# Two groups of a recurrence run half a step apart, and tile operations stand at other places between its parts

## The chip, the cores and the metric

The kernel runs on one core of a Trainium2 chip. Its engines each run a program of their own, in order: PE (TensorE, matrix products), DVE (VectorE), ACT (ScalarE), POOL (GpSimd) and SP (SyncE, which issues the DMAs). They meet through semaphores. The metric is the device time of one execution in microseconds (us), the median of several runs.

## What is computed

The reference is an audio tower, all in float32. A frame transform turns 64 x 20000 samples into 158 frames of 128 values for each of 64 time steps, and after a normalisation an attention layer without softmax over positions follows, and a mixture-of-experts feed-forward. What matters here is the second recurrence of the attention, which can't be taken in parallel over time, since its query comes from its own last output:

```
def rec_step(carry, inp):
    R, h = carry
    zt, kt, vt, bt = inp
    qh = softmax(h)
    v_old = einsum('bhij,bhj->bhi', R, kt)
    R = R + (bt * (vt - v_old))[..., :, None] * kt[..., None, :]
    h = zt + einsum('bhij,bhj->bhi', R, qh)
    return (R, h), h
```

It has 64 steps for each of 158 frames and 8 heads; R is 64 x 64.

## The kernel before, in words

**Tiles.** 80 tiles of two frames each are worked off one after the other (`tiles_and_recurrence`). For each tile TensorE projects, forms Gram matrices and solves a triangular system by repeated squaring (`round_`, `finish_x`), each product being copied out of its accumulator by ACT before the next can use it. The results (keys rk, updates u, z and the states s before steps 32, 40, 48 and 56) go to scratch memory.

**The recurrence** (class `Recurrence`) takes 16 tiles' chains at once, as two groups of 128 chains, one chain a partition. There are five such pairs of groups: those of pairs 0 to 3 run beside the next 16 tiles each, the last beside the first 16 batches of the feed-forward stage. Each step t of a group has four parts. KEY: products of the keys with the exponential of h (`expo`). SCORE: DVE sums them to scores. VALUE: products of updates and scores, DVE's `inverse` of the exponential's sum, and ACT's `last_columns`. STATE: DVE's long sum over all columns (L312) and its maximum (L316), then ACT's `next_state`: shift (L371), exponential (L374), new h (L378).

Up to step 31 the products run over all earlier steps. From step 32 (the state form) POOL multiplies in the KEY part a small tail product (L283) and then 60 of 64 columns of a state matrix (L285), ACT the other 4; the sum then runs over 66 to 73 columns. POOL has no VALUE part there. A step waits on its own group's step before through `expo`.

**The order** is fixed in each engine's program. `PARTS` lists all parts of a pair of groups in one order for all engines; the parts have weights (`part_weight`, 2.3 each from step 32), and a tile k of 16 takes the parts whose summed weight falls into its share (`position`). In the `body` of each engine, `recur(x, k, a, b)` emits the parts between the fractions a and b of the tile, and between these calls stand the tile's own operations. Tile 0 of 16 takes the first 8 steps, the other 15 equal shares of the rest of the weight, 911.8 in all. In the feed-forward stage `beside_batch` cuts the same list into 16 batches: ACT takes parts after each gelu (L1611), DVE after each expert's accumulate (L1686), POOL in two pieces around a power. SP stores outputs and loads states after each eighth step (`end_octaves`), counted by `steps_done` at group 1's STATE.

The list before:

```
PARTS = [(kind, t, g) for t in range(S) for kind in (KEY, SCORE, VALUE, STATE) for g in range(2)]
```

Of the kernel before, what the change touches and what calls it, by code (L numbers as in the profile page):

```python
# [47 lines left out]
PARTS = [(kind, t, g) for t in range(S) for kind in (KEY, SCORE, VALUE, STATE) for g in range(2)]  # L48
# [355 lines left out]
def tiles_and_recurrence(nc, recurrence, frames_d, mdct_d, wslow_d, gamma_d, beta_d, masks_d, res_d, rk_d, u_d, z_d,  # L404
# [7 lines left out]
    with ExitStack() as ctx:  # L412
# [497 lines left out]
        def _(dve):  # L910
# [109 lines left out]
            def body(i, rest, ln, x, k):  # L1020

                recur(x, k, 0.00, 0.12)
                if rest is not None:
                    rates(rest)
                recur(x, k, 0.12, 0.14)
                if rest is not None:
                    shift(rest, 0)
                recur(x, k, 0.14, 0.18)
# [11 lines left out]
                recur(x, k, 0.36, 0.38)  # L1040
                if rest is not None:
                    sums(rest, 1)
                recur(x, k, 0.38, 0.42)
                if rest is not None:
                    sums(rest, 2)
                recur(x, k, 0.42, 0.46)
                if rest is not None:
                    scale_values(rest, 1)
                recur(x, k, 0.46, 0.50)
# [15 lines left out]
                recur(x, k, 0.86, 0.88)  # L1065
                if rest is not None:
                    mask_strict_grams(rest, 1)
                recur(x, k, 0.88, 0.92)
                if rest is not None:
                    mask_strict_grams(rest, 2)  # L1070
                recur(x, k, 0.92, 0.95)
                if rest is not None:
                    mask_strict_grams(rest, 3)
                recur(x, k, 0.95, 1.00)
# [4 lines left out]
        def _(act):  # L1079
# [110 lines left out]
            def body(i, rest, ln, x, k):  # L1190
                copy_first(i, 0)
                recur(x, k, 0.000, 0.023)
                copy_first(i, 1)
                recur(x, k, 0.023, 0.047)
                copy_first(i, 2)
                recur(x, k, 0.047, 0.070)
                copy_first(i, 3)
                recur(x, k, 0.070, 0.093)
                if rest is not None:
                    exp_rates(rest)  # L1200
                recur(x, k, 0.093, 0.117)
                if rest is not None:
                    exp_rows(rest, 0)
                recur(x, k, 0.117, 0.140)
# [11 lines left out]
                recur(x, k, 0.620, 0.646)  # L1216
# [630 lines left out]
```

How the kernel before makes its waits and increments, by code:

```python
    def load(self, sp, x):  # L213
        if not (isinstance(x, int) and x == 0):
            for g in range(2):
                sp.wait_ge(self.sum_ok[g], S * x)
                sp.sem_inc(self.held, 1)
                sp.wait_ge(self.h_out[g], 16 * OCTAVES * x)
                sp.sem_inc(self.held, 1)
        self.load_steps(sp, x, 0, HEAD_STEPS)
        if not (isinstance(x, int) and x == PAIRS - 1):
            self.load_rest(sp, x)
# [21 lines left out]
    def end_octave(self, sp, x, m):  # L245
        rows = slice(OCTAVE * (m % RESIDENT), OCTAVE * (m % RESIDENT + 1))
        for g in range(2):
            sp.wait_ge(self.h_ok[g], S * x + OCTAVE * (m + 1))
            sp.sem_inc(self.held, 1)
            sp.dma_start(self.chains(self.h_d, x, g, OCTAVE * m, OCTAVE),
                         self.Z[g][:, rows, :].rearrange("p t d -> p (t d)")).then_inc(self.h_out[g], 16)
            n = m + 2 - RESIDENT
            if 1 <= n < len(LEVELS):
                self.load_state(sp, x, g, n)
            if 2 <= n < len(LEVELS):
                self.load_tail(sp, x, g, n)
        if m < RESIDENT:
            for g in range(2):
                sp.wait_ge(self.h_out[g], 16 * (OCTAVES * x + m + 1))
                sp.sem_inc(self.held, 1)
                sp.dma_start(self.Z[g][:, rows, :].rearrange("p t d -> p (t d)"),
                             self.chains(self.z_d, x, g, OCTAVE * (m + RESIDENT), OCTAVE))\
                    .then_inc(self.octave_in[g][m], 16)
```

## Time and profile before

| what | value |
|---|---|
| median of 3 runs | 8094.71 us (8083.46 to 8098.73) |
| profiled execution | 8081.61 us, span 8079.8 us |
| busy, share of the span | PE 75%, PEld 66%, DVE 54%, ACT 57%, POOL 51% |
| mean granted TensorE clock | 0.856 |
| chain that ended last | PE 11%, of it ffn_dn 5% and ffn_up 5% |

The span is the time from the first to the last instruction of the profiled execution. PEld is TensorE's weight load, which overlaps its products. The granted clock is a share of full speed, 2.4 GHz. A row of the grouped views has the line of the code, engine, operation, output and inputs, shapes and count, then the busy time in us, the mean of one in ns, and the idle time of the engine just before these instructions with what ended it. The chain that ended last follows only the feed-forward stage in detail, so the stages before it are read by stretches.

### The profile page before, as it was taken

The numbers are of one execution on the slowest core, as the hardware profiler recorded it, in microseconds if no ns is written. First come the engines' busy times: TensorE is split into PE (matmuls) and PEld (weight loads), VectorE is DVE, ScalarE is ACT, GpSimd is POOL, SyncE is SP. The second block draws the span as 40 slices with busy tenths as digits, with TensorE's granted clock in tenths as the row PEclk, the third lists the DMA queues.
The fourth block names the chain that finished last, engine by engine and source line by source line (L and its number), as shares of the span: only waits on it lengthen the run. The fifth ranks groups of instructions, "written<-read, shape, count | busy, mean of one in ns | idle before, by whom it ended". The sixth has DMA issues, their size and how long they took to land. (4 is left out here: it accounts for less than half of the span.)

```text
span 8079.8 us, 271556 instructions
## 1 busy us (share of the span) xinstructions
PE 6099.3 (75%) x110960; PEld 5314.3 (66%) x110960; DVE 4380.2 (54%) x8175; ACT 4626.6 (57%) x12582; POOL 4108.8 (51%) x1564
## 2 busy tenths in 40 slices
PE   8988777777677777687776787776566666699999
PEld 6777666666566666676666666665455555588888
DVE  2222466566566666566666666665566556622222
ACT  4444566555565555565555565555676766544444
POOL 0000187676487777387767387776366655400000
PEclk9999898788888888898888888887778777799999
DMA  2222322221322221322221322222201110000000
GB/s 47 41 48 47 104 47 62 61 59 37 97 47 62 63 57 35 104 49 59 59 63 29 105 47 62 55 63 56 95 18 35 40 38 14 12 19 16 19 16 13
DMA packets 778773, 404.05 MB, mean 50 GB/s; under 512 B 687242, under 2 KB 728468, under 8 KB 772116
## 3 DMA queue, kind: packets, MB, share of 16 engines
q1 hardware_dynamic: 777620, 387.35, 20.0%
q8 instruction: 885, 14.50, 0.7%
q14 instruction: 268, 2.20, 0.1%
HBM read 188.07 MB, written 178.19 MB: 45 GB/s over the span
## 5 line engine op out<-in xcount | busy, mean ns | idle before, releaser
L312 DVE TENSOR_REDUCE sums<-prod 128x64 f32<-128x4288 f32 (+31 forms) x640 | 1948.9, 3045 | 533.4 <-issue 280.7
L1557 PE MATMUL ffn_up<-ffn_x2T,ffn_w 128*128 128x256 f32 x3200 | 885.5, 417 | 374.7 <-ACT ffn_hid L1611 373.6
L285 POOL TENSOR_TENSOR prod<-KU,expo 128x3840 f32<-128x3840 f32 x160 | 1147.7, 7173 | 0.0
L285 POOL TENSOR_TENSOR prod<-SA,expo 128x3840 f32<-128x3840 f32 x160 | 1146.8, 7167 | 0.0
L759 PE MATMUL xps<-X,PQ 64*64 64x64 f32 x20480 | 942.6, 240 | 265.4 <-ACT PQ L1127 212.7
L759 PEld LDWEIGHTS xps<-X,PQ 64*64 64x64 f32 x20480 | 828.6, 153 | 364.0 <-issue 363.4
L1611 ACT ACTIVATE ffn_hid<-ffn_up,ffn_b 128x256 f32<-128x256 f32 x1600 | 692.8, 471 | 640.2 <-PE ffn_up L1557 632.0
L270 POOL TENSOR_TENSOR prod<-KU,expo 128x576 f32<-128x576 f32 (+11 forms) x240 | 708.8, 2966 | 529.8 <-ACT expo L374 528.8
L1568 PEld LDWEIGHTS ffn_dn<-ffn_w,ffn_hid 128*128 128x128 f32 x6400 | 905.6, 219 | 84.5 <-ACT ffn_hid L1611 42.9
L786 PE MATMUL ring<-PQ 64*64 64x64 f32 x20480 | 923.2, 232 | 45.3 <-ACT kqT L1112 20.6
L1568 PE MATMUL ffn_dn<-ffn_w,ffn_hid 128*128 128x128 f32 x6400 | 910.5, 303 | 46.2 <-ACT ffn_hid L1611 40.1
L1557 PEld LDWEIGHTS ffn_up<-ffn_x2T,ffn_w 128*128 128x128 f32 x3200 | 583.8, 203 | 543.3 <-ACT ffn_hid L1611 480.2
L782 PE MATMUL ring<-PQ 64*64 64x64 f32 x15360 | 678.0, 227 | 243.8 <-ACT PQ L1123 224.2
L283 POOL TENSOR_TENSOR tailprod<-tailKU,expo 128x64 f32<-128x64 f32 (+7 forms) x320 | 256.0, 800 | 1187.7 <-ACT expo L374 1187.7
L786 PEld LDWEIGHTS ring<-PQ 64*64 64x64 f32 x20480 | 812.9, 148 | 49.5 <-issue 49.4
L371 ACT ACTIVATE shift<-minus_max,einv 128x1 f32<-128x1 f32 x630 | 184.5, 293 | 1001.3 <-DVE minus_max L316 1000.2
L782 PEld LDWEIGHTS ring<-PQ 64*64 64x64 f32 x15360 | 586.3, 141 | 260.5 <-issue 259.6
L1123 ACT COPY PQ<-ring 128x512 f32<-128x512 f32 x960 | 551.3, 581 | 270.5 <-PE ring L786 270.2
L1267 POOL TENSOR_TENSOR soft<-expd,rowinv 128x512 f32<-128x512 f32 x240 | 250.9, 1054 | 891.6 <-DVE rowinv L971 891.6
L1686 DVE SCALAR_TENSOR_TENSOR ffn_acc<-ffn_dn,ffn_cw,ffn_acc 128x128 f32<-128x128 f32 x800 | 242.7, 345 | 837.1 <-PE ffn_dn L1568 836.6
L1134 ACT COPY X<-xps 128x512 f32<-128x512 f32 x960 | 557.2, 582 | 132.7 <-PE xps L759 128.1
L298 DVE TENSOR_REDUCE scores<-prod 128x1 f32<-128x64 f32 (+31 forms) x320 | 396.6, 1249 | 319.1 <-POOL prod L270 318.6
(126 smaller groups left out, 10739.3 us busy)
## 6 DMA issues: line engine op xcount, KB each, us to landing
s_scratch<-level SPq DMA_DIRECT2D x640, 128.0 KB, 2.8
SA<-s_scratch SPq DMA_DIRECT2D x20, 2048.0 KB, 14.2
KU<-s_scratch SPq DMA_DIRECT2D x20, 2048.0 KB, 9.8
rk_scratch<-soft SPq DMA_DIRECT2D x160, 128.0 KB, 2.7
rkrow<-soft SPq DMA_DIRECT2D x80, 256.0 KB, 2.4
u_scratch<-X SPq DMA_DIRECT2D x160, 128.0 KB, 2.7
z_scratch<-zrow SPq DMA_DIRECT2D x160, 128.0 KB, 2.7
h_scratch<-Z SPq DMA_DIRECT2D x80, 256.0 KB, 3.2
```

Of the source, the lines that this page charges most:

```text
L270: eng.tensor_tensor(self.key_rows(g, n), self.KU[g][:, 0, 0:n, :], self.expo[g][:].unsqueeze(1).to_broadcast([P, n, D]), ALU.mult).then_in ...
L285: pool.tensor_tensor(self.value_columns(g, t, m, D), self.state_of(g, t)[:, m:D, :], self.expo[g][:, m:D].unsqueeze(2).to_broadcast([P, D ...
L298: dve.tensor_reduce(self.scores[g][:, 0:n], self.tailprod[g][:, 0:n, :] if state_form(t) else self.key_rows(g, n), AX_X, ALU.add).then_inc ...
L312: dve.tensor_reduce(self.sums[g][:, t % 2, :], self.value_columns(g, t, 0, columns(t)).rearrange("p s d -> p d s"), AX_X, ALU.add).then_in ...
L759: return pe.matmul(xps[u // 2][w, h, :], Q[u][w, n, :], rhs, start=False, stop=last, skip_group_check=True)
L782: pe.matmul(bank[w, n * S:(n + 1) * S], Q[u][w, n, :], PW[u][w, n, :], start=True, stop=True)
L786: sq = pe.matmul(bank[w, (4 + n) * S:(5 + n) * S], PW[u][w, n, :], Q[u][w, n, :], start=True, stop=True)
L1123: act.copy(PQ[u][:].rearrange("p k n c -> p (k n c)"), ring[use % 3][:]).then_inc(ring_read, 1)
L1134: act.copy(X[s][:], xps[s][:]).then_inc(x_ok, 1)
L1557: pe.matmul(up[slot][:, 0:T], w1[:, e, f * P:(f + 1) * P], x2T[par][:], start=True, stop=True)\
L1568: last = pe.matmul(dn[e % 2][:, k * IN:(k + 1) * IN], hid[e % 2][:, f, k * P:(k + 1) * P], w2[:, e, f, :], start=(f == 0), stop=(f == FC - 1))
L1611: act.activation(hid[e % 2][:, f, :], up[n % 3][:, 0:T], ACT.Gelu, bias=b1[:, n:n + 1])\
```

## The change

From step 32 on, `PARTS` is in another order: group 1's STATE of the step before comes between group 0's KEY and SCORE, and group 0's STATE comes behind group 1's KEY. In a tile's `body` the fractions at which the tile's operations stand between the parts are others on DVE, ACT and POOL, and a few tile operations change places with each other: on DVE the key sums and the third shift, and the second causal mask and `norm1`; on ACT the third row exponential stands behind round 1 where it stood ahead of it, and the four `copy_level` have parts between them at wider distances; on POOL the third `normalise` and the first `rstd_of`. TensorE's and SP's programs and the feed-forward stage's code are as they were; the stage takes its parts from the new list.

```diff
-PARTS = [(kind, t, g) for t in range(S) for kind in (KEY, SCORE, VALUE, STATE) for g in range(2)]
+PARTS = [(kind, t, g) for t in range(STATE_FIRST) for kind in (KEY, SCORE, VALUE, STATE) for g in range(2)]
+for t in range(STATE_FIRST, S):
+    PARTS += [(KEY, t, 0)] + ([(STATE, t - 1, 1)] if t > STATE_FIRST else []) + [(SCORE, t, 0), (VALUE, t, 0),
+                                                                              (KEY, t, 1), (STATE, t, 0),
+                                                                              (SCORE, t, 1), (VALUE, t, 1)]
+PARTS += [(STATE, S - 1, 1)]
...
@@ DVE, body @@
-                recur(x, k, 0.18, 0.32)
+                recur(x, k, 0.160, 0.260)
+                if rest is not None:
+                    sums(rest, 0)
+                recur(x, k, 0.260, 0.300)
                 if rest is not None:
                     shift(rest, 2)
-                recur(x, k, 0.32, 0.34)
-                if rest is not None:
-                    sums(rest, 0)
-                recur(x, k, 0.34, 0.36)
+                recur(x, k, 0.300, 0.320)
+                if rest is not None:
+                    sums(rest, 1)
+                recur(x, k, 0.320, 0.340)
                 if rest is not None:
                     scale_values(rest, 0)
...
-                recur(x, k, 0.50, 0.58)
+                recur(x, k, 0.460, 0.520)
                 mask_causal_grams(i, 0)
-                recur(x, k, 0.58, 0.62)
+                recur(x, k, 0.520, 0.580)
+                mask_causal_grams(i, 1)
+                recur(x, k, 0.580, 0.600)
                 if ln is not None:
                     norm1(ln)
-                recur(x, k, 0.62, 0.68)
-                mask_causal_grams(i, 1)
-                recur(x, k, 0.68, 0.78)
+                recur(x, k, 0.600, 0.740)
                 if ln is not None:
                     norm2(ln)
-                recur(x, k, 0.78, 0.86)
+                recur(x, k, 0.740, 0.780)
                 if rest is not None:
                     mask_strict_grams(rest, 0)
...
@@ ACT, body @@
-                round_(i, 0, x, k, 0.140, 0.280)
+                recur(x, k, 0.100, 0.110)
+                round_(i, 0, x, k, 0.110, 0.230)
                 if rest is not None:
                     exp_rows(rest, 1)
-                recur(x, k, 0.280, 0.300)
+                recur(x, k, 0.230, 0.250)
+                round_(i, 1, x, k, 0.250, 0.360)
                 if rest is not None:
                     exp_rows(rest, 2)
-                recur(x, k, 0.300, 0.320)
-                round_(i, 1, x, k, 0.320, 0.460)
-                round_(i, 2, x, k, 0.460, 0.620)
+                recur(x, k, 0.360, 0.400)
+                round_(i, 2, x, k, 0.400, 0.520)
+                recur(x, k, 0.520, 0.550)
                 if rest is not None:
                     copy_turned(rest)
...
+                recur(x, k, 0.840, 0.860)
+                copy_z(i)
+                recur(x, k, 0.860, 0.890)
+                copy_level(i, 0)
+                recur(x, k, 0.890, 0.920)
+                copy_level(i, 1)
+                recur(x, k, 0.920, 0.950)
+                copy_level(i, 2)
                 recur(x, k, 0.950, 0.975)
-                copy_z(i)
-                for n in range(len(LEVELS)):
-                    recur(x, k, 0.975 + 0.005 * n, 0.980 + 0.005 * n)
-                    copy_level(i, n)
-                recur(x, k, 0.995, 1.000)
+                copy_level(i, 3)
+                recur(x, k, 0.975, 1.000)
...
@@ POOL, body @@
-                recur(x, k, 0.00, 0.49)
+                recur(x, k, 0.000, 0.380)
                 if rest is not None:
                     normalise(rest, 0)
-                recur(x, k, 0.49, 0.53)
+                recur(x, k, 0.380, 0.420)
                 if rest is not None:
                     normalise(rest, 1)
-                recur(x, k, 0.53, 0.56)
+                recur(x, k, 0.420, 0.480)
+                if rest is not None:
+                    normalise(rest, 2)
+                recur(x, k, 0.480, 0.540)
                 if ln is not None:
                     rstd_of(ln, 0)
...
```

## Rows read from the trace of the kernel before

**Rows 1.** The page: busy time of each engine, its share of the span, its instructions
```profile
PE 6099.3 (75%) x110960; PEld 5314.3 (66%) x110960; DVE 4380.2 (54%) x8175; ACT 4626.6 (57%) x12582; POOL 4108.8 (51%) x1564
```

**Rows 2.** Busy time by stretch: tiles alone, tiles beside, batches beside state-form steps (core 0)
```profile
core 0: us, PE busy (x) PEld busy (x) DVE busy (x) ACT busy (x) POOL busy (x), PEclk, DMA share, GB/s
100.00:850.00 750.00, 674.83 (x17492) 591.76 (x17490) 196.41 (x588) 351.06 (x686) 58.65 (x70) 0.95 0.26 46
2557.00:3265.00 708.00, 503.37 (x11287) 435.78 (x11287) 447.49 (x612) 406.01 (x1254) 495.97 (x162) 0.83 0.24 56
6175.00:7017.00 842.00, 527.85 (x2730) 446.49 (x2728) 544.53 (x770) 561.78 (x1418) 491.69 (x134) 0.76 0.08 24
```

**Rows 3.** Waits over the whole span: waited for, total us, times, longest
```profile
POOL tailprod L283 <- ACT expo L374: 1187.7, 156, 19.6
```

**Rows 4.** POOL groups, 2557 to 3265 us: busy, mean ns, idle before, its releaser
```profile
L285 POOL TENSOR_TENSOR prod<-KU,expo 128x3840 f32<-128x3840 f32 x32 | 229.9, 7183 | 0.0
L285 POOL TENSOR_TENSOR prod<-SA,expo 128x3840 f32<-128x3840 f32 x27 | 193.5, 7167 | 0.0
L283 POOL TENSOR_TENSOR tailprod<-tailKU,expo 128x256 f32<-128x256 f32 (+7 forms) x58 | 48.4, 835 | 199.0 <-ACT expo L374 199.0
```

**Rows 5.** DVE groups in the same stretch, same columns
```profile
L312 DVE TENSOR_REDUCE sums<-prod 128x64 f32<-128x4352 f32 (+7 forms) x60 | 287.6, 4793 | 72.6 <-issue 40.5 <-ACT prod L339 32.1
L980 DVE SCALAR_TENSOR_TENSOR PQ<-ab,rate,masks 128x64 f32<-128x64 f32 x144 | 29.8, 275 | 33.1 <-PE ab L707 33.1
...
L925 DVE TENSOR_SCALAR x<-ab,meanvar,rstd 128x128 f32<-128x128 f32 x9 | 3.7, 408 | 39.3 <-POOL rstd L1259 39.3
...
L942 DVE RECIPROCAL rate<-bexp 128x16 f32<-128x16 f32 x9 | 2.2, 250 | 43.7 <-ACT bexp L1100 43.7
L937 DVE TENSOR_SCALAR norm_shift<-meanvar,rstd 128x1 f32<-128x1 f32 x9 | 1.9, 208 | 20.5 <-POOL rstd L1259 20.5
```

**Rows 6.** ACT, the same stretch
```profile
L371 ACT ACTIVATE shift<-minus_max,einv 128x1 f32<-128x1 f32 x58 | 17.0, 294 | 158.1 <-DVE minus_max L316 158.1
```

**Rows 7.** Order of time around one pair of sums: start us, duration us, instruction
```profile
2879.10 5.02 DVE L312 TENSOR_REDUCE sums<-prod 128x64 f32<-128x4672 f32 x1 [11.01 <-issue]
...
2884.15 0.22 DVE L316 TENSOR_REDUCE minus_max<-sums 128x1 f32<-128x64 f32 x1
...
2884.29 5.01 DVE L312 TENSOR_REDUCE sums<-prod 128x64 f32<-128x4672 f32 x1
...
2884.73 0.44 ACT L374 ACTIVATE expo<-sums,shift,einv 128x64 f32<-128x64 f32 x1
...
2885.34 0.32 POOL L283 TENSOR_TENSOR tailprod<-tailKU,expo 128x64 f32<-128x64 f32 x1 [12.66 <-ACT expo L374]
```

**Rows 8.** POOL groups, 6175 to 7017 us, beside batches
```profile
L283 POOL TENSOR_TENSOR tailprod<-tailKU,expo 128x128 f32<-128x128 f32 (+7 forms) x62 | 50.3, 811 | 344.6 <-ACT expo L374 344.6
```

**Rows 9.** ACT groups, the same stretch
```profile
L374 ACT ACT_TABLE_LOAD x62 | 79.5, 1283 | 1.1
```

**Rows 10.** DVE groups, the same stretch
```profile
L1686 DVE SCALAR_TENSOR_TENSOR ffn_acc<-ffn_dn,ffn_cw,ffn_acc 128x128 f32<-128x128 f32 x200 | 60.7, 348 | 178.7 <-PE ffn_dn L1568 178.6
L1667 DVE TENSOR_SCALAR ffn_x<-ffn_acc,ffn_meanvar,ffn_rstd 128x128 f32<-128x128 f32 x20 | 30.3, 1717 | 0.0
...
L1735 DVE TENSOR_TENSOR ffn_prob<-ffn_lexp,ffn_linv 128x16 f32<-128x16 f32 x10 | 23.3, 2333 | 0.3
...
L1729 DVE TENSOR_TENSOR ffn_logit<-ffn_logit,ffn_lmax 128x16 f32<-128x16 f32 x10 | 21.5, 2150 | 0.3
```

**Rows 11.** Order of time while POOL runs a product beside the router
```profile
6901.73 4.82 DVE L1729 TENSOR_TENSOR ffn_logit<-ffn_logit,ffn_lmax 128x16 f32<-128x16 f32 x1
...
6907.31 7.04 POOL L285 TENSOR_TENSOR prod<-KU,expo 128x3840 f32<-128x3840 f32 x1
...
6907.64 6.62 DVE L1735 TENSOR_TENSOR ffn_prob<-ffn_lexp,ffn_linv 128x16 f32<-128x16 f32 x1
```

**Rows 12.** ACT, 100 to 850 us: one copy of this kind per tile
```profile
L1144 ACT COPY zrow<-ring 128x512 f32<-128x512 f32 x14 | 8.2, 586 | 21.3 <-PE ring L835 21.3
```

More of the change, by code:

```diff
@@ L1020, in body @@
             def body(i, rest, ln, x, k):
-                recur(x, k, 0.00, 0.12)
+                recur(x, k, 0.000, 0.100)
                 if rest is not None:
                     rates(rest)
-                recur(x, k, 0.12, 0.14)
+                recur(x, k, 0.100, 0.120)
                 if rest is not None:
                     shift(rest, 0)
-                recur(x, k, 0.14, 0.18)
+                recur(x, k, 0.120, 0.160)
                 if rest is not None:
                     shift(rest, 1)
-                recur(x, k, 0.18, 0.32)
+                recur(x, k, 0.160, 0.260)
@@ L1039, in body @@
                     scale_values(rest, 0)
-                recur(x, k, 0.36, 0.38)
-                if rest is not None:
-                    sums(rest, 1)
-                recur(x, k, 0.38, 0.42)
+                recur(x, k, 0.340, 0.420)
                 if rest is not None:
                     sums(rest, 2)
-                recur(x, k, 0.42, 0.46)
+                recur(x, k, 0.420, 0.440)
                 if rest is not None:
                     scale_values(rest, 1)
-                recur(x, k, 0.46, 0.50)
+                recur(x, k, 0.440, 0.460)
@@ L1059, in body @@
-                recur(x, k, 0.68, 0.78)
+                recur(x, k, 0.600, 0.740)
                 if ln is not None:
                     norm2(ln)
-                recur(x, k, 0.78, 0.86)
+                recur(x, k, 0.740, 0.780)
                 if rest is not None:
                     mask_strict_grams(rest, 0)
-                recur(x, k, 0.86, 0.88)
+                recur(x, k, 0.780, 0.800)
                 if rest is not None:
                     mask_strict_grams(rest, 1)
-                recur(x, k, 0.88, 0.92)
+                recur(x, k, 0.800, 0.840)
@@ L1069, in body @@
                 if rest is not None:
                     mask_strict_grams(rest, 2)
-                recur(x, k, 0.92, 0.95)
+                recur(x, k, 0.840, 0.880)
                 if rest is not None:
                     mask_strict_grams(rest, 3)
-                recur(x, k, 0.95, 1.00)
+                recur(x, k, 0.880, 1.000)
             schedule(dve, prologue, body, lambda x: None)
@@ L1190, in body @@
             def body(i, rest, ln, x, k):
+                recur(x, k, 0.000, 0.020)
                 copy_first(i, 0)
-                recur(x, k, 0.000, 0.023)
+                recur(x, k, 0.020, 0.035)
                 copy_first(i, 1)
-                recur(x, k, 0.023, 0.047)
+                recur(x, k, 0.035, 0.050)
                 copy_first(i, 2)
-                recur(x, k, 0.047, 0.070)
+                recur(x, k, 0.050, 0.065)
                 copy_first(i, 3)
-                recur(x, k, 0.070, 0.093)
+                recur(x, k, 0.065, 0.080)
@@ L1217, in body @@
                 copy_last(i, 0)
-                recur(x, k, 0.646, 0.671)
+                recur(x, k, 0.570, 0.585)
                 copy_x(i, 3, 0)
-                recur(x, k, 0.671, 0.697)
+                recur(x, k, 0.585, 0.600)
                 copy_last(i, 1)
-                recur(x, k, 0.697, 0.723)
+                recur(x, k, 0.600, 0.615)
                 copy_last(i, 2)
-                recur(x, k, 0.723, 0.749)
+                recur(x, k, 0.615, 0.630)
                 copy_x(i, 3, 1)
-                recur(x, k, 0.749, 0.774)
+                recur(x, k, 0.630, 0.645)
@@ L1227, in body @@
                 copy_last(i, 3)
-                recur(x, k, 0.774, 0.800)
+                recur(x, k, 0.645, 0.670)
                 copy_x(i, 4, 0)
-                recur(x, k, 0.800, 0.825)
+                recur(x, k, 0.670, 0.690)
                 copy_x(i, 4, 1)
-                recur(x, k, 0.825, 0.850)
+                recur(x, k, 0.690, 0.730)
                 copy_temp(i, 0)
-                recur(x, k, 0.850, 0.875)
+                recur(x, k, 0.730, 0.750)
                 copy_temp(i, 1)
-                recur(x, k, 0.875, 0.890)
+                recur(x, k, 0.750, 0.790)
@@ L1237, in body @@
                 if ln is not None:
                     norm2(ln)
-                recur(x, k, 0.890, 0.900)
+                recur(x, k, 0.790, 0.800)
                 if ln is not None:
                     scale_normedT(ln)
-                recur(x, k, 0.900, 0.925)
+                recur(x, k, 0.800, 0.820)
                 copy_x(i, 5, 0)
-                recur(x, k, 0.925, 0.950)
+                recur(x, k, 0.820, 0.840)
                 copy_x(i, 5, 1)
-                recur(x, k, 0.950, 0.975)
```

12 lines of the change are left out of this document (4 added, 8 removed).

## The prediction

> **What bounds the kernel now.** I read the page's busy line first: no engine is busy for more than 75% of the span [rows 1], so the time lies in waits between engines, and the stretches must be looked at singly. The busy times by stretch give three that matter [rows 2]. Tiles alone (100 to 850 us) are nearly full of TensorE work: 675 of 750 us at a granted clock of 0.95; 14 tiles in 750 us are 53.6 us a tile [rows 12]. Tiles beside steps in the state form (2557 to 3265 us) take 708 us for 9 tiles (L925 runs once a tile, x9 in [rows 5]), so 78.7 us a tile, and no engine is over 71%: PE 503, POOL 496, DVE 447, ACT 406. Feed-forward batches beside state-form steps (6175 to 7017 us) take 842 us with ACT at 562, DVE 545, PE 528 and POOL 492.
>
> In the table of waits POOL's small product of a step waited 1187.7 us for ACT's exponential, in 156 waits [rows 3]. In the tile stretch 59 large products ran, 29.5 steps in 708 us, 24.0 us a step; the tail products waited 199.0 us [rows 4]. POOL's work and these waits make 695 of the 708 us: POOL sets the pace there, and the waits are what can be won. Beside the batches 31 steps take 842 us (27.2 each), and POOL waits 344.6 us [rows 8]. That leaves 1187.7 - 344.6 = 843.1 us over the 4 x 32 steps beside tiles, 6.6 us a step, and 344.6 / 32 = 10.8 us a step beside batches.
>
> The order of time shows why. DVE sums group 0 for 5.0 us and then group 1 for 5.0 us; POOL, idle for 12.66 us, starts when group 0's exponential is there, 6.2 us after the first sum began (2879.10 to 2885.34), and then has both groups' products to run [rows 7]. Group 1's sum and exponential hide under group 0's product; group 0's hide under nothing, since both sums stand together in DVE's program behind both products.
>
> **The change part by part.** No operation is added or removed, and POOL's own order of state-form products is the same (K0, K1, K0, K1); tile operations that POOL runs move by a product at most.
>
> (1) *State and score parts.* Each engine now has group 1's STATE of step t-1 between group 0's KEY and SCORE, and group 0's STATE behind group 1's KEY. So group 0's sum can start when its own product ends, while POOL runs group 1's. A large product with its tail product is 471.8 / 59 = 8.0 us [rows 4]. The chain from the end of a product back to POOL is sum, maximum, shift, exponential: the 6.2 us of [rows 7] at the longest tail, about 6.0 at the mean sum of 4.79 [rows 5]. Cover 8.0 less chain 6.0 leaves 2.0 us a half step. Without delays all 1187.7 us would go; that is the bound of the gain. Its other bound is below nothing (rival D).
>
> (2) *What is late next, beside tiles.* Group 0's sum stands behind tile operations that wait. Per step of the 29.5: x waits 39.3 us in all for POOL's rstd, which now comes behind a product, right before a STATE; I charge it whole. The masks wait 33.1 for TensorE, rate 43.7 for ACT, norm_shift 20.5 for POOL [rows 5]; they stand where some of it falls beside a running product, so I charge half, 48.7. Together 88.0 / 29.5 = 3.0 us a step. The bounds are 0 and the whole 136.6 / 29.5 = 4.6. DVE's sums waited 32.1 us for ACT's last columns, 1.1 a step; ACT stays in program order, so I keep that. Residual idle 4.1 against 6.6: 2.5 us a step won, over 128 steps 320 us. A step is then 21.5 us and a tile, which holds 3.30 steps (weights: 8 parts x 2.3 in a fifteenth of 911.8), 71 us. PE (17.1 us a step from [rows 2]) stays below that.
>
> (3) *Beside batches.* The code of the batches is untouched; only the parts' order is new. The chain has a table load more, 1.28 us; there is one for each of 62 exponentials already [rows 9], so none is added, but the slack is 8.0 - 7.3 = 0.7 us. DVE's accumulate waits 178.7 us for TensorE, 5.8 a step [rows 10]; half on the path, 2.9. Two gelus or accumulates of about 0.5 to 0.6 us ahead of each exponential, less the slack, 0.8. The third item is a price seen in the order of time: while POOL runs a product, DVE's L1729 takes 4.82 us and L1735 6.62 us, ending just as the product does [rows 11]; their means are 2.15 and 2.33, that of L1667 1.72 [rows 10], where operations of the same size take 0.25 (L942) and 0.35 (L1686). That is 2.1 + 1.9 + 2 x 1.4 = 6.8 us for each of 10 batches, 2.2 a step. Residual 2.9 + 0.8 + 2.2 = 5.9, against 10.8: 4.9 us a step won, over 32 steps 157 us.
>
> The Trainium skill has a rule for it (SBUF — State Buffer, section "SBUF: two separate sides"): VectorE and GpSimd share a pair of ports by an exclusive lock, and a VectorE operation with two SBUF inputs or in a two-port mode is blocked until the GpSimd instruction ends. By that rule the trace agrees, and a POOL that is busier blocks more; this speaks against the change, and is rival C.
>
> (4) *Steps below 32 and tiles without a recurrence.* Their parts keep their order; only tile operations move (the third row exponential behind round 1, the second causal mask ahead of the x norm). These were waits on TensorE with room; I take nothing, and +-1 us for each of some 36 tiles (16 alone, 5 in each of 4 pairs), the size of one group of four masks at 0.275 us [rows 5].
>
> (5) *SyncE.* It counts a step done at group 1's STATE, which moves by some two parts, 0.04 of a tile. Octave ends stay in the same tiles (8, 11, 13, 15), state loads start an octave ahead. Nothing.
>
> Sum: 320 + 157 = 477 us. The profiled execution took 8081.6 us (span 8079.8), so 7605; the median of the runs, 8094.7, is 13 us higher, so **7618 us**.
>
> **The rivals.**
> A, *the ideal*: the placement absorbs nearly all. Residual 1.1 us a step beside tiles and 3 beside batches: 5.5 x 128 + 7.8 x 32 = 954 us, 7140. For it: no engine would be busy for more than 17.1 of 18.5 us a step. Against it: that leaves PE (17.1), POOL (16.8) and DVE (15.2) all near full, in programs that wait for each other in order.
> B, *the tile's own chain takes over*: TensorE and ACT hand products and copies back and forth, 53.6 us undisturbed at clock 0.95, and the clock is 0.83 here [rows 2]. If a tile stays at 73 us where 3.30 x 24.0 = 79 are spent, 1.8 us a step go, 230 us, with 2 us a step beside batches 294: 7801.
> C, *batches gain nothing*: each of the four blocked operations of a batch meets a product, so the 4.9 us go to blocked DVE and TensorE waits. Gain 320 alone: 7775.
> D, *slower*: ACT now stops for a maximum at two separate places of a step. It waits 158.1 us in the stretch, 2.7 for each of 58 [rows 6]. If each stop showed a whole sum, 5.0 us, because the tile copies near it are themselves waiting for TensorE, which waits for ACT, a tile were 53.6 + 6.6 x 5.0 = 87 us, 8 more, 2.4 a step, 310 us: 8405. It decides from (79 - 53.6) / 6.6 = 3.8 us a stop. Against it: a KEY part and some copies stand between a group's last columns and its STATE.
> E, *no change*: where one late engine still chains both groups, as at a tile operation that waits for both, POOL's waits are merely split in two. Then 8095.
>
> **How the numbers follow.** Forecast (7480 to 7720) 0.44, A 0.12, B 0.18, C 0.13, D 0.09, E 0.04. Faster is all but the last two, 0.87. What can't be told from no change is 0.2%, 16 us: same 0.04, slower 0.09. The range reaches up past B and C to 7880 and down to 7380, half way to A; outside lie D, E and half of A, 0.19.
>
> **What would show it.** POOL's idle time ahead of the tail product near 4 us a step beside tiles and 6 beside batches, now spread over both groups where group 1 had none; the two sums no longer adjacent on DVE; a tile near 71 us and a batch-stretch step near 22. ACT's wait for the maximum under 3 us each. If TensorE's wait for ACT's copies grows and a tile stays over 75 us, it is B; if DVE's L1729 and L1735 go to 4 us and more and the batch stretch doesn't shrink, C. The forecast fails if the masks and x, put in front of a STATE, are reached late in every tile, or if steps below 32, which I took as untouched, lose more than their 36 us.

## The result, and the profile after

The changed kernel takes 7700.1 us (7699.5 to 7704.6) against 8090.6 us, a ratio of 0.952 (95% interval 0.950 to 0.954): 390 us less, where 477 were forecast. The profiled execution's span is 7702.8 us, 377 us less. The kernel before took 8083 to 8110 us over all its executions, on several chips. Cut at DVE's long sums, the two traces differ like this:

| stretch | before, us | after, us | difference |
|---|---|---|---|
| up to the first sum | 912 | 920 | +8 |
| steps 0 to 31 beside tiles, 4 pairs | 1653 | 1575 | -78 |
| steps 32 to 63 beside tiles, 4 pairs | 2958 | 2629 | -329 |
| between pairs | 149 | 125 | -25 |
| steps 0 to 31 beside batches | 499 | 494 | -5 |
| steps 32 to 63 beside batches | 841.5 | 896.5 | +55 |
| the rest | 1067 | 1064 | -3 |

The +8 of the first row can't be told from the scatter: over the runs below this stretch takes 909 to 919 us with the tile code of before and 913 to 928 with the new one. Beside tiles the gain is larger than forecast; beside batches, where 157 us were forecast, there is a loss. The page's busy line ([rows 1]):

```profile
PE 6007.5 (78%) x110960; PEld 5252.1 (68%) x110960; DVE 4324.1 (56%) x8175; ACT 4624.1 (60%) x12584; POOL 4137.0 (54%) x1564
```

and the busy times of three stretches, tiles alone, tiles beside state-form steps and batches beside them ([rows 2]):

```profile
100.00:850.00 750.00, 672.63 (x17323) 589.71 (x17323) 193.53 (x582) 346.69 (x681) 58.07 (x69) 0.95 0.26 46
2460.00:3060.00 600.00, 458.56 (x10795) 400.39 (x10791) 429.49 (x594) 387.79 (x1204) 485.09 (x158) 0.89 0.25 55
5754.00:6638.00 884.00, 542.35 (x2750) 466.42 (x2748) 483.87 (x767) 560.24 (x1418) 494.52 (x133) 0.78 0.08 23
```

TensorE's granted clock beside state-form steps is 0.89 after 0.83, and beside batches 0.78 after 0.76; each is a mean over times at 2.4 GHz and times at 1.2 GHz. POOL's wait ahead of its tail products, in the table of waits ([rows 3]):

```profile
POOL tailprod L288 <- ACT expo L379: 822.4, 242, 14.2
```

and its groups in 2460 to 3060 us ([rows 4]):

```profile
L290 POOL TENSOR_TENSOR prod<-KU,expo 128x3840 f32<-128x3840 f32 x32 | 231.0, 7218 | 0.0
L290 POOL TENSOR_TENSOR prod<-SA,expo 128x3840 f32<-128x3840 f32 x25 | 180.4, 7217 | 0.0
L288 POOL TENSOR_TENSOR tailprod<-tailKU,expo 128x320 f32<-128x320 f32 (+7 forms) x56 | 46.8, 836 | 94.2 <-ACT expo L379 94.2
```

242 waits are where 156 were, and they are shorter: both groups wait now. Less the 364.9 us beside batches below, 457.5 us are left for 128 steps beside tiles, 3.6 us a step after 6.6 by the prediction's sum. (Counted pair by pair it is 438.8 us, 3.4 a step, after 838.0, 6.5 a step; the window of 5754 to 6638 us misses some waits of the last pair.) From the starts of group 0's large products in steps 32 and 63, a step is 20.6 us after 23.6 (mean of 4 pairs), and a tile 69 us after 78, from one ACT copy of `zrow` to the next. DVE's groups in the same stretch ([rows 5]):

```profile
L317 DVE TENSOR_REDUCE sums<-prod 128x64 f32<-128x4416 f32 (+7 forms) x58 | 278.5, 4802 | 120.2 <-issue 75.2 <-ACT prod L344 44.9
L985 DVE SCALAR_TENSOR_TENSOR PQ<-ab,rate,masks 128x64 f32<-128x64 f32 x144 | 29.5, 276 | 7.7 <-PE ab L712 7.7
...
L930 DVE TENSOR_SCALAR x<-ab,meanvar,rstd 128x128 f32<-128x128 f32 x9 | 3.6, 405 | 2.0 <-POOL rstd L1270 2.0
...
L947 DVE RECIPROCAL rate<-bexp 128x16 f32<-128x16 f32 x8 | 2.0, 251 | 19.2 <-ACT bexp L1104 19.2
L942 DVE TENSOR_SCALAR norm_shift<-meanvar,rstd 128x1 f32<-128x1 f32 x9 | 1.8, 204 | 1.5 <-POOL rstd L1270 1.5
```

and ACT's wait for the maximum there ([rows 6]):

```profile
L376 ACT ACTIVATE shift<-minus_max,einv 128x1 f32<-128x1 f32 x56 | 16.5, 294 | 130.7 <-DVE minus_max L321 130.7
```

The waits that were to stay are nearly gone: x 2.0 us after 39.3, norm_shift 1.5 after 20.5, masks 7.7 after 33.1, rate 19.2 after 43.7. In their place DVE waits right ahead of its sums: 44.9 us for ACT's last columns (32.1 before) and 75.2 us (40.5) for which the profile names no releaser. The times of the trace do: ahead of each sum, one of POOL's product, ACT's last columns (their product with Z comes last) and DVE's own instruction before it ends last. Over both groups, steps 33 to 62 of the 4 pairs, 240 sums:

| ends last ahead of the sum | before | after |
|---|---|---|
| POOL's product | 1 | 0 |
| ACT's last columns | 72 | 207 |
| DVE's own program | 167 | 33 |

So no sum of the changed kernel waits for POOL's product, and most wait for ACT. POOL's tail products in order of time show where in a tile this happens (a row without brackets had no idle time before it):

```profile
2716.99 0.32 POOL L288 TENSOR_TENSOR tailprod<-tailKU,expo 128x64 f32<-128x64 f32 x1 [3.74 <-ACT expo L379]
...
2728.82 0.32 POOL L288 TENSOR_TENSOR tailprod<-tailKU,expo 128x64 f32<-128x64 f32 x1 [4.08 <-ACT expo L379]
...
2738.45 0.45 POOL L288 TENSOR_TENSOR tailprod<-tailKU,expo 128x128 f32<-128x128 f32 x1
...
2747.35 0.46 POOL L288 TENSOR_TENSOR tailprod<-tailKU,expo 128x128 f32<-128x128 f32 x1
...
2755.21 0.61 POOL L288 TENSOR_TENSOR tailprod<-tailKU,expo 128x192 f32<-128x192 f32 x1
...
2763.21 0.59 POOL L288 TENSOR_TENSOR tailprod<-tailKU,expo 128x192 f32<-128x192 f32 x1 [0.22 <-ACT expo L379]
```

From 2738 to 2763 us POOL runs almost without a pause, 8.3 us on average from one tail product to the next (8.9 where a row of the softmax stands between). The pauses are at the tile's edge, up to 2729 us. This tile is typical: of the 439 us that POOL waits beside tiles, 65% fall into the first four tenths of a tile, counted from ACT's copy of `zrow` (at 2704.96 us here). There ACT's last columns of eight rows stand behind a copy of a level, which waits for TensorE, and DVE's sum waits for them; the next stop is rate, which waits for ACT. First ACT's rows, then DVE's:

```profile
2706.78 0.58 ACT L1154 COPY level<-ring 128x512 f32<-128x512 f32 x1 [1.26 <-PE ring L853]
...
2708.34 2.08 ACT L344 ACTIVATE prod<-tailKU,scores 128x64 f32<-128x64 f32 x8
2710.26 0.40 ACT L344 ACTIVATE prod<-Z,esum 128x64 f32<-128x64 f32 x1
```

```profile
2710.74 5.02 DVE L317 TENSOR_REDUCE sums<-prod 128x64 f32<-128x4672 f32 x1 [5.46 <-issue]
...
2719.79 0.25 DVE L947 RECIPROCAL rate<-bexp 128x16 f32<-128x16 f32 x1 [3.11 <-ACT bexp L1104]
```

**Beside batches.** The groups of POOL, then ACT, then DVE in 5754 to 6638 us ([rows 8 to 10]):

```profile
L288 POOL TENSOR_TENSOR tailprod<-tailKU,expo 128x192 f32<-128x192 f32 (+7 forms) x61 | 49.5, 811 | 364.9 <-ACT expo L379 364.9
```

```profile
L379 ACT ACT_TABLE_LOAD x61 | 78.3, 1283 | 1.1
...
L376 ACT ACTIVATE shift<-minus_max,einv 128x1 f32<-128x1 f32 x61 | 18.0, 295 | 194.4 <-DVE minus_max L321 194.2
```

```profile
L317 DVE TENSOR_REDUCE sums<-prod 128x64 f32<-128x4288 f32 (+7 forms) x62 | 296.4, 4781 | 199.0 <-issue 171.3 <-ACT prod L344 27.7
L1697 DVE SCALAR_TENSOR_TENSOR ffn_acc<-ffn_dn,ffn_cw,ffn_acc 128x128 f32<-128x128 f32 x200 | 60.2, 342 | 119.3 <-PE ffn_dn L1579 119.0
...
L1746 DVE TENSOR_TENSOR ffn_prob<-ffn_lexp,ffn_linv 128x16 f32<-128x16 f32 x10 | 15.2, 1523 | 0.3
...
L1740 DVE TENSOR_TENSOR ffn_logit<-ffn_logit,ffn_lmax 128x16 f32<-128x16 f32 x10 | 8.4, 839 | 0.3
...
L1678 DVE TENSOR_SCALAR ffn_x<-ffn_acc,ffn_meanvar,ffn_rstd 128x128 f32<-128x128 f32 x20 | 6.9, 398 | 0.0
```

A step takes 28.5 us after 27.1 (31 steps each), and POOL waits 364.9 us after 344.6. The prices of operations blocked by POOL's products fell (L1740 0.84 us after 2.15, L1678 0.40 after 1.72, L1746 1.52 after 2.33, and L1673, which the prediction left out, 1.15 after 2.19): the loss isn't there. What grew is ACT's wait for the maximum, 194.4 us, against this row of the kernel before in 6175 to 7017 us:

```profile
L371 ACT ACTIVATE shift<-minus_max,einv 128x1 f32<-128x1 f32 x62 | 18.2, 294 | 123.8 <-DVE minus_max L316 123.8
```

and DVE's wait ahead of its sums, 199.0 us (31.1 before, by the same view). The order of time of one step, from one group's shift to the same group's next:

```profile
6196.43 0.29 ACT L376 ACTIVATE shift<-minus_max,einv 128x1 f32<-128x1 f32 x1 [0.55 <-DVE minus_max L321]
6196.74 1.28 ACT L379 ACT_TABLE_LOAD   x1
...
6198.04 0.44 ACT L379 ACTIVATE expo<-sums,shift,einv 128x64 f32<-128x64 f32 x1
...
6198.71 0.32 POOL L288 TENSOR_TENSOR tailprod<-tailKU,expo 128x64 f32<-128x64 f32 x1 [14.09 <-ACT expo L379]
6198.83 1.28 ACT L1622 ACT_TABLE_LOAD   x1
...
6201.92 0.42 ACT L344 ACTIVATE prod<-Z,esum 128x64 f32<-128x64 f32 x1
...
6202.43 4.55 DVE L317 TENSOR_REDUCE sums<-prod 128x64 f32<-128x4224 f32 x1 [5.06 <-issue]
...
6207.33 0.30 ACT L376 ACTIVATE shift<-minus_max,einv 128x1 f32<-128x1 f32 x1 [1.02 <-DVE minus_max L321]
...
6209.55 0.45 POOL L288 TENSOR_TENSOR tailprod<-tailKU,expo 128x128 f32<-128x128 f32 x1 [3.10 <-ACT expo L379]
...
6212.06 4.97 DVE L1673 TENSOR_SCALAR ffn_vareps<-ffn_meanvar 128x2 f32<-128x2 f32 x1
...
6216.84 4.54 DVE L317 TENSOR_REDUCE sums<-prod 128x64 f32<-128x4224 f32 x1
...
6221.73 0.29 ACT L376 ACTIVATE shift<-minus_max,einv 128x1 f32<-128x1 f32 x1 [6.46 <-DVE minus_max L321]
...
6223.94 0.45 POOL L288 TENSOR_TENSOR tailprod<-tailKU,expo 128x128 f32<-128x128 f32 x1 [6.15 <-ACT expo L379]
```

Each half step is one closed loop. ACT takes one group's shift at 6196.43 and its exponential at 6198.04, with a table load ahead of it and one behind, then gelus and the other group's last columns (to 6202.34); the other group's sum starts at 6202.43 though its product had ended at 6184.6; its maximum lets ACT go on at 6207.33, and so on. Sums stand 14 us apart, and POOL idles for 14.1, 3.1 and 6.2 us here, 6.0 on average. At 6212.06 DVE's L1673 is held for 4.97 us, up to the end of POOL's product at 6217.01: the lock of rival C is still there, in single places. Over steps 33 to 62 none of the 60 sums starts for the end of its product: 36 start when ACT's last columns are done and 24 when DVE's own program comes to them.

### The profile page after: what moved, and what is told of

It reads as the page before. It is cut to its first block and busy times, and to the rows that moved or that the text cites. A ratio compares the mean times of both kernels' runs of the same rounds, so it can differ in the third digit from the quotient of the medians.

```text
span 7702.8 us, 271558 instructions
## 1 busy us (share of the span) xinstructions
PE 6007.5 (78%) x110960; PEld 5252.1 (68%) x110960; DVE 4324.1 (56%) x8175; ACT 4624.1 (60%) x12584; POOL 4137.0 (54%) x1564
## 5 line engine op out<-in xcount | busy, mean ns | idle before, releaser
L764 PE MATMUL xps<-X,PQ 64*64 64x64 f32 x20480 | 889.8, 230 | 117.5 <-ACT PQ L1131 93.3
L791 PE MATMUL ring<-PQ 64*64 64x64 f32 x20480 | 896.6, 227 | 96.6 <-ACT kqT L1116 70.4
L764 PEld LDWEIGHTS xps<-X,PQ 64*64 64x64 f32 x20480 | 778.6, 144 | 205.3 <-issue 204.9
L791 PEld LDWEIGHTS ring<-PQ 64*64 64x64 f32 x20480 | 784.1, 143 | 103.8 <-issue 103.3
L787 PE MATMUL ring<-PQ 64*64 64x64 f32 x15360 | 658.0, 222 | 59.4 <-ACT PQ L1127 41.6
L288 POOL TENSOR_TENSOR tailprod<-tailKU,expo 128x64 f32<-128x64 f32 (+7 forms) x320 | 255.0, 797 | 822.4 <-ACT expo L379 822.4
L787 PEld LDWEIGHTS ring<-PQ 64*64 64x64 f32 x15360 | 570.1, 138 | 69.8 <-issue 68.9
L1643 POOL TENSOR_TENSOR ffn_rstd<-ffn_vareps,ffn_minus_half 128x2 f32<-128x2 f32 x40 | 27.7, 691 | 1040.7 <-DVE ffn_vareps L1673 1040.5
## 6 DMA issues: line engine op xcount, KB each, us to landing
SA<-s_scratch SPq DMA_DIRECT2D x20, 2048.0 KB, 14.1
```

The lines of the kernel that those rows point to most:

```text
L288: pool.tensor_tensor(self.tailprod[g][:, 0:n, :], self.tail_of(g, t, 0), self.expo[g][:].unsqueeze(1).to_broadcast([P, n, D]), ALU.mult).t ...
L764: return pe.matmul(xps[u // 2][w, h, :], Q[u][w, n, :], rhs, start=False, stop=last, skip_group_check=True)
L787: pe.matmul(bank[w, n * S:(n + 1) * S], Q[u][w, n, :], PW[u][w, n, :], start=True, stop=True)
L791: sq = pe.matmul(bank[w, (4 + n) * S:(5 + n) * S], PW[u][w, n, :], Q[u][w, n, :], start=True, stop=True)
```

## The experiments

All are compared by four numbers: the median time; the length of a state-form step beside tiles (mean of 4 pairs) and beside batches, from the starts of group 0's large products in steps 32 and 63, by 31; and the time from a pair's first sum to that of step 32 beside tiles. The last six kernels leave a part of the work out or put an easier one in its place, and have one execution each. The profiles say how far a single one can be read: over runs with the same code there, the stretch of state-form steps beside batches repeats within 1 us (841.5 to 841.6 in four, 896.0 to 896.5 in three), and that beside tiles lies between 2622 and 2638 us in six, 0.1 us a step.

| kernel | median, us | state step, tiles | steps 0 to 31 | state step, batches |
|---|---|---|---|---|
| before | 8090.6 | 23.6 | 413 | 27.1 |
| changed | 7700.1 | 20.6 | 394 | 28.5 |
| order_only | 7927.1 | 21.9 | 413 | 28.5 |
| places_only | 7942.4 | 23.1 | 397 | 27.1 |
| pool_places | 8006.6 | 23.0 | 410 | 27.1 |
| ffn_lockstep | 7666.4 | 20.6 | 395 | 27.1 |
| exp_paired | 7565.8 | 20.6 | 394 | 25.9 |
| light_half | 7803.9 | 20.6 | 416 | 28.5 |
| before_short | 7911.1 | 22.5 | 414 | 26.1 |
| after_short | 7683.7 | 20.5 | 395 | 27.8 |
| before_sum_short | 7807.4 | 21.9 | 416 | 25.2 |
| after_sum_short | 7406.1 | 18.8 | 396 | 26.5 |
| half_no_gelu | 7392.3 | 20.6 | 396 | 23.8 |
| lock_no_gelu | 7422.9 | 20.6 | 396 | 24.4 |

### The two halves of the change

order_only: the kernel before with the new `PARTS`.

> The new list of parts, with the tile operations at the fractions of before. Theory (the order frees the sums): a state-form step beside tiles falls from 23.7 us to at most 21.8 and POOL's wait ahead of its tail products beside tiles from 821 us to under 560; the stretch beside batches is slow as in the changed kernel (28.5 us a step, +42 us). Together about 7830 us (7760 to 7900). Rival (the places do it): the time stays above 8020 us and the step above 23.

places_only: the changed kernel with the old list.

```diff
+PARTS = [(kind, t, g) for t in range(S) for kind in (KEY, SCORE, VALUE, STATE) for g in range(2)]
```

> The list of parts of before, with the tile operations at the new fractions. Theory: the state-form step stays above 23 us beside tiles, since both sums still stand together; the steps below 32, whose parts keep their order in either kernel, gain the 18 us a pair that the changed kernel shows, 72 us; about 8020 us (7970 to 8080). Rival (the places do it): under 7850 us.

Measured: 0.979 (0.977 to 0.980) and 0.981 (0.979 to 0.982), so 168 and 152 us less than the kernel before of the same chip. Neither stayed in its range: the order alone gives less than was said and the places more. With the order alone POOL's wait beside tiles fell from 838 to 621 us, where under 560 was expected, and the step to 21.9, where at most 21.8 was; the rival (above 8020 us, step above 23) is out all the same. With the places alone the steps below 32 gained 63 us of the 72 that were expected. The two parts add up to 320 us, and together they give 390: each is worth more beside the other. Steps 32 on take their gain from the order (1.7 us a step) more than from the places (0.5), and both together give 3.0, more than the sum; steps below 32 gain by the places alone, and the loss beside batches comes with the order alone.

One thing that the places do is seen in TensorE's wait for POOL's softmax rows ahead of turning the keys, over the whole span. In this order the kernel before, places_only, order_only, changed:

```profile
PE ring L691 <- POOL soft L1267: 251.8, 87, 8.1
```

```profile
PE ring L691 <- POOL soft L1273: 91.5, 48, 7.4
```

```profile
PE ring L696 <- POOL soft L1272: 188.8, 69, 8.0
```

```profile
PE ring L696 <- POOL soft L1278: 36.2, 21, 5.3
```

So one engine's places were tried alone, on the kernel before:

```diff
 # POOL, body
-                recur(x, k, 0.00, 0.49)
+                recur(x, k, 0.000, 0.380)
                 if rest is not None:
                     normalise(rest, 0)
...
```

> The kernel before, with only POOL's tile operations at their new fractions (normalise at 0.38, 0.42, 0.48 where it stood at 0.49, 0.53, 0.58; the two rstd earlier too). TensorE waited 251.8 us for POOL's softmax rows in the kernel before, 91.5 with all new places and the old list. Theory (the places gain because TensorE's turn of the keys no longer waits for rows that stand behind POOL's products): POOL's places bring at least half of the 152 us, 7940 to 8020, TensorE's wait for the rows falls under 150 us, and steps below 32 gain at least 10 us a pair. Rival (the gain is ACT's and DVE's new places): less than 50 us, above 8045.

Measured 0.989 (0.987 to 0.991), 89 us less: over half of the 152, in steps 32 on. Most of the wait is gone:

```profile
PE ring L691 <- POOL soft L1267: 44.2, 17, 5.6
```

The part on steps below 32 was a miss: they gained 3 us a pair, not 10. The other 13 of their 16 us come with ACT's or DVE's places, which were not tried apart. Nor does this run single out the softmax rows: it moves both rstd too, and DVE's waits for rstd (for x and norm_shift together) fell from 267 to 183 us.

Those two waits also answer to the order. Over the whole span, x's wait for rstd, 158.6 us in the kernel before, is this with the places alone, then with the order alone:

```profile
DVE x L925 <- POOL rstd L1265: 128.3, 24, 9.5
```

```profile
DVE x L930 <- POOL rstd L1264: 34.8, 41, 3.3
```

norm_shift's goes from 108.0 to 143.1 with the places and to 18.1 with the order. With the masks' wait for TensorE it is the other way round: 286.5 us before, 134.0 with the places, 275.1 with the order.

### The loss beside batches

ffn_lockstep: as the changed kernel, but `beside_batch` and `steps_done` of the fifth pair use the list of before.

```diff
+LOCKSTEP = [(kind, t, g) for t in range(S) for kind in (KEY, SCORE, VALUE, STATE) for g in range(2)]
...
-    return parts_in(batch_position(i, f), batch_position(i, until))
+    return parts_in(batch_position(i, f), batch_position(i, until), LOCKSTEP)
```

> The changed kernel, but the fifth pair, beside the feed-forward batches, keeps the list of before. Theory (the loss beside batches comes of the order, ACT stopping at two places a step): the stretch of its state-form steps goes from 884 back to 842 us, the whole to 7658 us (7645 to 7672), under both kernels. Rival (the loss comes from something that the tile stage hands over, or from the granted clock): 7700 within 10 us.

Measured 7666.4 us (7663 to 7676), 0.947 (0.945 to 0.949) of the kernel before, with the batch stretch as it was, and 34 us under the changed kernel. The loss comes of the order. The stretch gives its 55 us back, but the fifth pair's steps 0 to 31 take 8 us more (501 after 494), and the rest of the difference to 34 us lies in stretches whose code is the same. half_no_gelu and lock_no_gelu ask through what:

```diff
-                        act.activation(hid[e % 2][:, f, :], up[n % 3][:, 0:T], ACT.Gelu, bias=b1[:, n:n + 1])\
+                        act.activation(hid[e % 2][:, f, :], up[n % 3][:, 0:T], ACT.Identity, bias=b1[:, n:n + 1])\
```

> The changed kernel with an identity in place of the gelu in the experts, so that ACT never changes its table there. Theory (beside batches each half step is one loop: sum, maximum, exponential, gelus, products, accumulate, next sum): both loads of 1.28 us leave each half step, 5.1 us a step, 28.5 to 23.4, 159 us in the stretch. Rival (the stretch is bound by something beside the loop): under 60 us.

> The kernel whose fifth pair keeps the list of before, with the same identity. Theory: of the four loads of a step those of group 0 lie under group 1's sum of 4.8 us, so 2.6 us a step go, 27.1 to 24.5, 80 us in the stretch; without loads the half-step order is then the faster one. Rival (ACT's busy time counts): as much as in the half-step order, 5.1 a step.

Measured: 28.5 to 23.8, 4.7 us a step, and 27.1 to 24.4, 2.7 us a step. Both as the loop says, and the sign turns: without the loads the half-step order is the faster one, 748.8 us for the stretch after 759.3, where with them it is the slower by 55. A second figure bears it out: in steps 0 to 31 beside batches, where both kernels have the order of before, both gain 2.7 to 2.8 us a step, as lockstep does later. So with the loads each group's exponential pays its own pair in the loop; in lockstep those of group 0 lie under group 1's sum. That led to exp_paired:

```diff
+            waiting = []
+
+            def on_act_paired(parts):
+                out = []
+                for part in parts:
+                    if part[0] == STATE and part[2] == 0:
+                        waiting.append(part)
+                    elif part[0] == STATE:
+                        out += waiting + [part]
+                        waiting.clear()
+                    else:
+                        out.append(part)
+                recurrence.on_act(act, PAIRS - 1, out)
...
```

> The kernel whose fifth pair keeps the list of before, and in that pair ACT takes group 0's shift, exponential and h right before group 1's, with no gelu between them, so that one load of the exponential's table serves both. Theory (the loop of sums, loads and gelus paces; a product's end has 11.6 us to spare before its sum): one exponential load and one gelu load less a step, 2.6 us, in nearly all 64 steps of the fifth pair: 100 to 165 us under 7666, 7500 to 7565. Rival (the first group's exponential now waits for both sums, and POOL starts 5 us later): 7666 or more.

Measured 7565.8 us, 0.936 (0.934 to 0.938): the fastest of the kernels that compute the whole, 6.4% under the kernel before and 101 us under ffn_lockstep: the gain is at the lower end of what was expected, the time 0.8 us outside the range. ACT's table loads over the whole span, ffn_lockstep and then exp_paired:

```profile
L1625 ACT ACT_TABLE_LOAD x146 | 187.3, 1283 | 2.5
...
L382 ACT ACT_TABLE_LOAD x110 | 141.1, 1283 | 1.9
```

```profile
L1639 ACT ACT_TABLE_LOAD x93 | 119.3, 1283 | 1.6
...
L382 ACT ACT_TABLE_LOAD x55 | 70.6, 1283 | 1.0
```

55 loads of the exponential's table and 53 of gelu's are gone. Of the gain 58 us are in steps 0 to 31 (501 to 443 us), but only 1.2 us a step, of the 2.6 expected, from step 32 on. Why half is missing there no run shows; that group 0's exponential, now late by a sum, is part of the loop is a guess.

The Trainium skill gives for a switch of table some 1.28 us for the load and 1.38 us for a drain beside it (ScalarE: Activation LUTs, "What ACT_TABLE_LOAD costs"). The load agrees; no drain shows here. In the changed kernel's trace a load starts 0.02 us behind the instruction before it and the next 0.02 us behind the load, and the loads that half_no_gelu takes away, 144 in 31 steps or 4.6 a step (the router's exponential has some of them), are worth 4.7 us a step, 1.0 each. An identity takes as long as a gelu here (464 ns after 471), so the loads are all that went.

### What paces a tile

before_short and after_short leave a third of POOL's large product out (and set `prod` to zero once at the start, which is not shown):

```diff
-        pool.tensor_tensor(self.value_columns(g, t, m, D), self.state_of(g, t)[:, m:D, :],
+        pool.tensor_tensor(self.value_columns(g, t, m, D - 20), self.state_of(g, t)[:, m:D - 20, :],
```

> The kernel before, with a third of POOL's large product left out (40 of 60 state columns; the others keep old values). A product falls from 7.2 to 4.8 us. Theory: with both groups' products in a row ahead of both sums, each product lies on the path of a step: near 4 us of 23.7 go in each step beside tiles, 4 to 5 of 27.1 beside batches; about 7450 us (7350 to 7600). Rival (the tile's own chain already paces): above 7800.

> The changed kernel with the same third of the product left out. In the changed kernel's trace a group's sum starts 6.5 us after its product's end (13.2 us beside batches), so the product is no longer what the sum waits for. Theory (DVE's and ACT's programs, tied to the tile, pace it now): the products get shorter and the sums start no sooner; under 1 us of 20.6 a step, about 7590 us (7540 to 7700), the batch stretch within 10 us. Rival (POOL still paces): 4 us a step, about 7060.

A product fell from 7.2 to 4.8 us. Beside tiles that gave 0.1 us a step in the changed kernel, no more than the scatter: the product is not on the path. That is what the times ahead of the sums say too. Beside batches it gave 0.7 us a step, 18 us in the stretch, where under 10 was expected, so there it isn't quite nothing. In the kernel before it gave 1.0 of 4.7 us, beside tiles and beside batches: the theory fell here, 7911 us is in its rival's range, and POOL did not set the pace even before. Most of the time went into POOL's wait, before_short and then after_short, where the whole kernels have 1187.7 and 822.4:

```profile
POOL tailprod L283 <- ACT expo L374: 1723.3, 211, 21.1
```

```profile
POOL tailprod L288 <- ACT expo L379: 1431.2, 274, 17.5
```

before_sum_short and after_sum_short shorten DVE's sum instead, from 4.8 to 3.4 us:

```diff
-        dve.tensor_reduce(self.sums[g][:, t % 2, :], self.value_columns(g, t, 0, columns(t)).rearrange("p s d -> p d s"),
+        dve.tensor_reduce(self.sums[g][:, t % 2, :], self.value_columns(g, t, 0, columns(t) - 20 * state_form(t))
+                          .rearrange("p s d -> p d s"),
```

> The kernel before, with the last 20 of 66 to 73 columns left out of DVE's sums from step 32 on. A sum falls from 4.8 to about 3.4 us. Theory (what stretches a tile is the time in which DVE sums and ACT stands at the maximum, not POOL's product): both sums of a step stand together and count whole, 2.8 us of 23.6 a step beside tiles, 90 us a pair; as much beside batches; about 7670 us (7600 to 7750). Rival (the tile's own chain of products and copies paces, as the short product could suggest): within 60 us of the kernel before.

> The changed kernel with the same 20 columns left out of the sums. Theory: the sums and ACT's stops for them still stretch the tile, but now part of a sum lies beside tile work: 1.5 to 2.5 us of 20.6 a step beside tiles, and beside batches, where each half step is one loop, the whole 2.8 us, 28.5 to 25.7; about 7360 us (7280 to 7460). Rival (the tile's own chain, level copies above all, paces now): under 0.8 us a step beside tiles, above 7520.

Of 2.7 us a step, 1.7 went in the kernel before and 1.8 in the changed one, and 1.9 and 2.0 beside batches. That both sums count whole, expected for the kernel before and beside batches, fell; that 1.5 to 2.5 us go beside tiles in the changed kernel held. So beside tiles a microsecond of sum is worth 0.6 to 0.7 us in either order, a microsecond of product 0.2 before and nothing after. The sums stretch the tile, though not alone. That its own chain is all that paces is out for the changed kernel (that rival was under 0.8); the kernel before lay between its two theories, and what makes up the rest of its step stays open.

### The half-step order below step 32

```diff
-PARTS = [(kind, t, g) for t in range(STATE_FIRST) for kind in (KEY, SCORE, VALUE, STATE) for g in range(2)]
-for t in range(STATE_FIRST, S):
+PARTS = [(kind, t, g) for t in range(POOL_FIRST) for kind in (KEY, SCORE, VALUE, STATE) for g in range(2)]
+for t in range(POOL_FIRST, S):
```

> The changed kernel with the half-step order from step 8 on, where it begins at 32. Steps 8 to 31 take some 330 us a pair (13.7 a step), and POOL waits 467 us for the exponential in them, all pairs together. Theory (the order frees POOL wherever POOL has a product to hide the other group's chain): 100 us less, 7600 (7540 to 7660). Rival (below 32 the products are 1 to 5 us, too short to cover a chain of the other group, and ACT stops twice): slower, 7720 to 7800.

Measured 7803.9 us, 104 us over the changed kernel; steps 0 to 31 take 416 us a pair after 394. The theory fell, and the rival's sign held (its range ended at 7800); whether for its reason, products too short to cover the other group's chain, was not tried by itself.

## Why the prediction was right in sum, and where it was not

**The order frees group 0's sum: right.** POOL's wait beside tiles stood ahead of group 0 alone and is now shared: 240 us ahead of group 0's and 199 ahead of group 1's tail products, of 838 before. The mean time from a product's end to the start of its sum, over steps 33 to 61, fell from 9.4 and 7.1 us (groups 0 and 1) to 6.4 and 6.5. The 2.0 us of slack were worked out as if that time were nothing. The signs that the prediction named came out beside tiles (3.4 us of POOL's idle time a step for 4, a tile of 69 us for 71, 2.3 us for each of ACT's waits for the maximum) and not beside batches (11.8 us for 6, a step of 28.5 for 22, 3.2 us a wait). So did half of rival B's sign: TensorE's wait for ACT's level copies grew from 37 to 121 us, but a tile took 69 us and not over 75.

**POOL sets the pace: wrong.** That POOL's work and waits fill the stretch ([rows 4]) is true of any engine with its waits. Beside tiles after_short shows a product worth nothing, before_short a fifth, and of 480 sums only one starts when POOL's product ends; what comes last is DVE's own program before the change and ACT's last columns after it. The sum came out near all the same, since POOL's work in a step did not change: its idle time has to fall by what the step falls (3.1 and 3.0 us), whatever paces.

**What is late next beside tiles: size off, 354 us (329 and the 25 between pairs) for 320.** The waits of x, norm_shift, masks and rate, charged at 3.0 us a step, fell from 136.6 to 30.4 us in the stretch: over the whole span those of x and norm_shift fell with the order, under which the prediction had kept x's whole, and that of the masks with the places. The residual, forecast as 4.1 us a step, is 3.6 by the same sum, but of another make: most of it lies at the tile's edge, where, in the tile shown, ACT's last columns stand behind the level copies. That the two residuals are near each other is luck, since the term that was to fill it went away and another came in.

**Beside batches: this step failed, +55 us for -157.** It let each sum start when its product ends, so that 8.0 us of product cover a chain of 7.3 with its table load, and added 5.9 us of waits. In the changed kernel a sum starts 13.2 us after its product's end (11.6 and 9.2 before, groups 0 and 1), so the chain doesn't start where the product ends. The runs show a loop in which each group's sum, loads, gelus and accumulate follow each other; splitting the two sums doubled the stops, and with them the loads that show. That is rival D's mechanism, given 0.09 for the tiles, at work in the one stretch where 1.28 us loads stand on both sides of the exponential. Rival C foresaw no gain here, for a reason that the rows refute: the blocked operations got shorter, 2.2 us a step in the forecast, 0.6 by the same sum after, with POOL as busy (492 and 495 us).

**Steps below 32 and tiles alone: not within the 36 us.** They gained 78 us beside tiles. Tiles alone took 54.0 us after 53.5, which can't be told from the scatter: over the runs it is 53.5 to 54.0 with the tile code of before and 53.4 to 54.4 with the new one. Moving tile operations was taken as free, but places_only shows 152 us for all places. Places were a lever of the same size as the order (168 us), and the prediction had a price for the order alone.

The errors are of opposite sign: 34 and 78 us more, 212 less, 100 in all, which is 377 us of span for 477. That 7700 us lies inside 7480 to 7720 is therefore in part luck: without the 78 us that it had no price for the time would have been outside. One thing stays apart: TensorE's granted clock rose along with the pace, and no run says how much of the gain it gave.

## What to carry to other kernels

An engine whose work and waits fill a stretch need not pace it: ask what its work would be worth if it were shorter, and look at how long after it the consumer really starts. Staggering two chains pays where other work fills the gap between their stops; where each stop carries a fixed cost, as the changes of table did here, pairing the stops was better, even at the price of a later start. When parts are reordered, look for the operations of the other job that stand behind a long one: moving those was worth nearly as much as the reordering here.

## What was not expected of the hardware

A load of ACT's table costs 1.28 us and nothing beside it, whether in front of the exponential or the gelu. What POOL's products cost DVE's small operations depends on where they meet and not on how busy POOL is: 6.8 us a batch in one order and 2.0 in the other. And TensorE's granted clock rose with the pace, without any change to its program: 0.83 to 0.89 in the stretch beside state-form steps, 0.856 to 0.886 over the span, with the same products in less time; its busy time fell from 6099 to 6008 us.
